# The first chunk's prologue reordered: x tiles first, norm chain in two parts, squares per pair of projections, sums of attention copied by ScalarE, second matrix quantised beside the first product

**Profile.** One profiled execution on the slowest core, in us unless ns is written; L12 is line 12 of the kernel. 1 busy time (PEld: TensorE's weight loads), 2 busy tenths in 40 slices (PEclk: granted clock), 3 DMA queues, 4 the chain that ended last, 5 costly groups with the idle time before them and its releaser, 6 DMA issues.

```text
span 3955.6 us, 81270 instructions; the slowest of 8 cores (3932.1 to 3955.6 us)
## 1 busy us (share of the span) xinstructions
PE 3651.8 (92%) x27580; PEld 1795.5 (45%) x27580; DVE 2081.4 (53%) x3169; ACT 2326.0 (59%) x5723; POOL 717.9 (18%) x1013
## 2 busy tenths in 40 slices
PE   2777987999999999999999999999999999999888
PEld 2333543445444454445444454445444454444433
DVE  2576555435662457526672457526573447624662
ACT  1775456754677547755677547755587547764131
POOL 2111132201330112201330122201230022200130
PEclk9556998999999999999999999999999999999999
DMA  7895579763335433362334524363334533352445
GB/s 187 185 262 182 149 156 169 167 229 102 130 116 171 170 105 137 113 229 99 134 116 152 187 100 143 115 216 110 130 122 139 192 108 134 114 207 93 149 143 202
DMA packets 101372, 599.86 MB, mean 152 GB/s; under 512 B 11588, under 2 KB 11636, under 8 KB 50800
## 3 DMA queue, kind: packets, MB, share of 16 engines
q1 hardware_dynamic: 81936, 507.59, 38.6%
q0 software_dynamic: 19040, 87.07, 9.8%
HBM read 601.95 MB, written 59.77 MB: 167 GB/s over the span
## 4 chain that ended last, share of the span: by engine, by line
PE 75%; DVE 11%; DMA 6%; issue 4%; ACT 2%; POOL 1%; DVEq 0%; ACTq 0%; POOLq 0%; SPq 0%
PE ps L624 11%; PE ps L474 11%; PE ps L510 11%; PE ps L641 10%; PE ps L305 6%; PE ps L288 6%; PE ps L545 5%; PE ps L271 4%; PE ps L343 3%; PE ps L489 3%; PE ps L593 2%; PE ps L529 2%; DMA ring<-wb 2%; DVE H L1161 1%; PE ps L478 1%
## 5 line engine op out<-in xcount | busy, mean ns | idle before, releaser
L713 ACT ACTIVATE E<-ps,mcols 128x512 bf16<-128x512 f32 x2048 | 1377.7, 684 | 512.2 <-PE ps L305 492.8
L474 PE MATMUL ps<-ring,xqT 128*128 128x512 fp8e4 x2048 | 486.5, 381 | 1.0 <-DVE rsT L1072 1.0
L510 PE MATMUL ps<-ring,H 128*128 128x512 fp8e4 x2048 | 473.7, 381 | 11.8 <-DMA ring<-w 11.8
L624 PE MATMUL ps<-H,ring 128*128 128x512 bf16 x2048 | 468.8, 383 | 0.0
L641 PE MATMUL ps<-ring,H 128*128 128x512 bf16 x2048 | 459.4, 379 | 0.0
L305 PEld LDWEIGHTS ps<-V,E 128*128 128x128 bf16 x8192 | 292.4, 102 | 308.9 <-issue 307.2
L305 PE MATMUL ps<-V,E 128*128 128x64 bf16 x8192 | 364.6, 200 | 68.9 <-DVE raw L922 67.6
L288 PE MATMUL ps<-qpk 64*128 64x512 bf16 x2048 | 406.0, 408 | 12.6 <-ACT E L713 10.1
L713 ACT ACTIVATION_READ_ACCUMULATOR E<-ps,mcols 128x1 f32 x2048 | 414.4, 202 | 0.0
L1460 DVE TENSOR_TENSOR H<-tmp 128x512 bf16<-128x512 f32 x256 | 177.0, 692 | 368.6 <-ACT tmp L889 368.5
L474 PEld LDWEIGHTS ps<-ring,xqT 128*128 128x128 bf16 x2048 | 200.9, 98 | 244.4 <-issue 4.5
(11 more groups left out here) (208 smaller groups left out, 4669.8 us busy)
## 6 DMA issues: line engine op xcount, KB each, us to landing
ring<-wb SPq DMA_DIRECT2D x334, 1024.0 KB, 5.3
ring<-w SPq DMA_DIRECT2D x192, 512.0 KB, 3.4
wb<-wc POOLq DMA_DIRECT2D x30, 1024.0 KB, 26.9
H<-wl SPq DMA_DIRECT2D x13, 2048.0 KB, 14.8
out<-xA POOLq DMA_DIRECT2D x32, 512.0 KB, 4.5
xA<-x POOLq DMA_DIRECT2D x28, 512.0 KB, 5.9
x<-wl SPq DMA_DIRECT2D x5, 2048.0 KB, 13.2
xA<-wl SPq DMA_DIRECT2D x4, 2048.0 KB, 19.6
```

What stands on the lines that cost most here:

```text
L474: e.matmul(ps[:], xqT[:, k * 512 + t * 128:k * 512 + t * 128 + 128], ring8[w % RING][:, k * 512:(k + 1) * 512], start=(k == 0), stop=False)
L510: ins = e.matmul(pss[i][:], hqT[p][:, fb * 256 + i * 128:fb * 256 + i * 128 + 128], ring8[w % RING][:, (fb % 8) * 512:(fb % 8) * 512 + 512 ...
L624: ins = e.matmul(ps[:], ring[w % RING][:, (fb % 4) * 1024 + k * 128: (fb % 4) * 1024 + k * 128 + 128], ymT[:, k * 512:(k + 1) * 512], star ...
L713: e.activation(out=E[:, es + 512 * a:es + 512 * a + 512], in_=Sps[2 * (s % 2) + a][:], func=AF.Exp, scale=1.0 / 32.0, bias=mcols[:, 2 * pr ...
```

**Starting point.**

| | PE | PEld | DVE | ACT | POOL |
|---|---|---|---|---|---|
| busy us of 3955.6 | 3651.8 | 1795.5 | 2081.4 | 2326.0 | 717.9 |

**Computes.**

```python
xn = _layernorm(x)                                    # x: (16, 2048, 1024) f32
x = x + attn0(xn, wq, bq, wu, bu) + ffn0(xn, w1, b1, w2, b2)
xn = _layernorm(x)
x = x + attn1(xn, ...) + ffn1(xn, ternary_weight, bias, act_scale)

def attn0(x, ...):                                    # queries are keys and values as well
    q = x @ wq.T + bq
    qh = q.reshape(16, b, s, 64)
    a = softmax(qh @ qh.T / sqrt(1024))               # per head group
    return (a @ qh).reshape(b, s, 1024) @ wu.T + bu

def bitlinear(x, w, b):                               # used twice in ffn0, gelu between, F = 4096
    x = x * rsqrt(mean(x * x) + 1e-5)
    xs = 127 / clip(max|x| per row, 1e-5);  xq = clip(round(x * xs), -128, 127) / xs
    ws = 1 / clip(mean|w| over the whole matrix, 1e-5);  wq = clip(round(w * ws), -1, 1) / ws
    return xq @ wq.T + b
# attn1: RWKV time mixing (k, v, r products, a scan over time, Wo, Wfk, Wfv, Wfr)
# ffn1: product with a ternary weight
```

**Patch.**

- The four tiles of x are loaded ahead of the parameter columns, each with a semaphore of its own. VectorE computes the statistics as tiles come; the ranges (`peaks`, `ln_range`) come later. GpSimd's norm chain is split: `ln_head` (scale and shift of the normalised tiles) runs first, the rest (`ln_chain`) after it, and the terms of b1 after both. The fill of zeros and the terms use ring buffers in place of E and V.
- ScalarE squares the projection per pair of columns, beside its evacuations. Transposes for V and the maxima alternate; the transposes for xq move behind the first attention steps.
- ScalarE copies attention's sums out of PSUM in chunk 0. VectorE runs `prep` without a place in the attention steps.
- The first product starts after 65 steps and after one transpose of normalised sums, for which VectorE has done preparation steps 0 to 28; steps 29 to 31 and the other three transposes lie beside the product. The last three loads of blocks are issued behind the first ring loads. Casts are issued at other points (one per second store, then four in the first product).

```diff
@@ -108,6 +108,8 @@
     PS = [st.enter_context(nc.psum_tensor(f"ps{i}", [128, 512], F32)) for i in range(8)]
     Dps, Sps, Aps = PS[0:3], PS[3:7], PS[7]
     b1rows = [tmp[:, 512 * i:512 * i + 1024].bitcast(BF16) for i in (3, 7)]
+    b1first = [xnT[:, 2048 * i:2048 * (i + 1)] for i in range(2)]
+    raw0 = [ring[2 + i][:, 2048:4096].bitcast(F32) for i in range(2)]
 
     def slot(i, n=1):
         return tmp[:, i * 512:(i + n) * 512]
@@ -142,7 +144,9 @@
     s_wq = [sem("s_wq0"), sem("s_wq1")]
     s_b1 = [sem(f"s_b1{i}") for i in range(2)]
     s_bp, s_bq, s_rs = sem("s_bp"), sem("s_bq"), sem("s_rs")
-    s_x0, s_x, s_out, s_bias, s_bs = (sem("s_x0"), [sem("s_x_0"), sem("s_x_1")], [sem("s_out0"), sem("s_out1")],
+    s_x0 = [sem(f"s_x0_{t}") for t in range(4)]
+    s_ln0, s_lnx, s_sq0 = sem("s_ln0"), sem("s_lnx"), sem("s_sq0")
+    s_x, s_out, s_bias, s_bs = ([sem("s_x_0"), sem("s_x_1")], [sem("s_out0"), sem("s_out1")],
                                       sem("s_bias"), sem("s_bs"))
     s_cast = {u: sem(f"s_cast{u}") for u in (WQ, WU, KVR, WO, FK, FV)}
     s_ld = [sem(f"s_ld{i}") for i in range(5)]
@@ -182,9 +186,21 @@
         now = (0 if u < 8 else u % 2 or lo >= 65) + more.get(u, 0)
         steps.append(range(lo, min(NGRP, lo + now)))
 
+    def stage_of(ld):
+        return {19: 0, 20: 1, 21: 3}.get(ld, ld % 5)
+
+    def stage_turn(ld):
+        return sum(stage_of(n) == stage_of(ld) for n in range(ld + 1))
+
+    def last_read(ld):
+        m, i = ld // 11, ld % 11
+        return 16 * m + (i if i < 3 else 5 + i) + 1
+
     XN_AT = {(0, 3): 0, (1, 0): 1, (1, 1): 2, (1, 2): 3}
     HT_AT = {0: 4, 1: 5, 3: 6, 4: 7}
     HEAD_AT = {2: [0], 3: [1], 4: [2], 5: [3, 4], 6: [5, 6], 9: [7], 10: [8], 11: [9], 12: [10]}
+
+    F1_AT = {(3, 3): (0, 1), (5, 3): (1, 0), (7, 0): (1, 1)}
 
     def sched(c, u):
         return steps[u] if c + 1 < NCH else range(0)
@@ -354,7 +372,10 @@
 
             if k == 0:
                 ps = take_s(("sqs", cc))
-                e.wait_ge(s_sq, 2 * (cc + 1))
+                if cc:
+                    e.wait_ge(s_sq, 2 * cc)
+                else:
+                    e.wait_ge(s_sq0, 8)
                 for pr in range(2):
                     for j in range(16):
                         i = e.matmul(ps[:, (pr * 16 + j) * 2:(pr * 16 + j) * 2 + 2],
@@ -451,16 +472,20 @@
         for t in range(4):
             xn_tr(0, t)
         q_proj(0, None)
-        for k in range(11):
+        for k in (0, 3, 1, 4, 2, 5, 6):
             head(0, k)
-        for s in range(NGRP):
+        for s in range(65):
             step(0, s)
-            if s in (20, 51):
-                m = s // 51
+            if 4 <= s < 8:
+                head(0, 3 + s)
+            if s == 40:
+                rs_tr(0)
+            if s in (18, 50):
+                m = s // 50
                 ps = take_bank(("tot", m))
                 e.wait_ge(s_ws, m + 1)
                 done["tot", m] = mark(e.matmul(ps[:, 0:1], bass.AP(cst, 8, [[16, 128], [0, 128]]), wsum[:, 16 + m:17 + m], start=True, stop=True))
-        rs_tr(0)
+        at_tr(0, 0, 0)
 
         for c in range(NCH):
 
@@ -477,7 +502,10 @@
                         e.wait_ge(s_b1[fb // 4], 16 * (c + 1))
                     done["f1", c, fb, t] = mark(e.matmul(
                         ps[:], rsT[:, t * 128:(t + 1) * 128],
-                        b1rows[fb // 4][:, (fb % 4) * 512:(fb % 4) * 512 + 512], start=False, stop=True))
+                        (b1rows if c else b1first)[fb // 4][:, (fb % 4) * 512:(fb % 4) * 512 + 512],
+                        start=False, stop=True))
+                    if c == 0 and (fb, t) in F1_AT:
+                        at_tr(0, *F1_AT[fb, t])
                 freed[w] = n["m"]
 
             cleared(e, ("an", c, 1, 1))
@@ -655,21 +683,31 @@
             for i in range(2):
                 e.dma_start(out=b1rows[i], in_=b1s.ap()[:, 2048 * i:2048 * i + 2048]).then_inc(s_b1[i], 16)
 
+        for t in range(4):
+            e.dma_start(out=xA[0][:, t * D:(t + 1) * D], in_=x_in[t]).then_inc(s_x0[t], 16)
         e.dma_start(out=cols[:], in_=pcols).then_inc(s_col, 16)
-        for t in range(4):
-            e.dma_start(out=xA[0][:, t * D:(t + 1) * D], in_=x_in[t]).then_inc(s_x0, 16)
-
-        for k in range(22):
-            if k >= 5:
-                m, i = (k - 5) // 11, (k - 5) % 11
-                e.wait_ge(s_stg, 16 * m + (i if i < 3 else 5 + i) + 1)
-            e.dma_start(out=stage[k % 5], in_=wl[8 * (k // 11) + (k % 11) % 8]).then_inc(s_ld[k % 5], 16)
+
+        def wl_load(k):
+            st_ = stage_of(k)
+            if stage_turn(k) > 1:
+                e.wait_ge(s_stg, max(last_read(n) for n in range(k) if stage_of(n) == st_))
+            e.dma_start(out=stage[st_], in_=wl[8 * (k // 11) + (k % 11) % 8]).then_inc(s_ld[st_], 16)
+
+        for k in range(19):
+            wl_load(k)
         first = {WQ: 2, WU: 2, KVR: 6, WO: 4, FK: 8, FV: 8}
         cast_of = {u: (WQ if u < WU else WU if u < KVR else KVR if u < WO else WO if u < FK else FK if u < FV else FV)
                    for u in range(W1)}
         for k, unit in enumerate(loads):
             if k < 2:
                 continue
+            if k == 2:
+                e.wait_ge(s_bq, 128)
+            if k == 6:
+                for n in range(19, 22):
+                    wl_load(n)
+            if k == 10:
+                e.wait_ge(s_an, 2)
             if k >= RING:
                 e.wait_ge(s_mm, freed[k - RING])
             if unit in cast_of and k < 80:
@@ -685,11 +723,9 @@
 
             c, pos = (k - 2) // NPASS, (k - 2) % NPASS
             if k == 5:
+                e.wait_ge(s_mm, done["q", 0, 7])
                 for i in range(2):
-                    e.wait_ge(s_pst[i], 16 * 9)
-                e.wait_ge(s_bx, 4)
-                e.wait_ge(s_bq, 128)
-                b1_load()
+                    e.dma_start(out=b1first[i], in_=b1s.ap()[:, 2048 * i:2048 * i + 2048]).then_inc(s_b1[i], 16)
             if pos == 53 and c + 1 < NCH:
                 e.wait_ge(s_kk, 32 * (c + 1))
                 b1_load()
@@ -713,10 +749,22 @@
                     e.activation(out=E[:, es + 512 * a:es + 512 * a + 512], in_=Sps[2 * (s % 2) + a][:],
                                  func=AF.Exp, scale=1.0 / 32.0, bias=mcols[:, 2 * pr + a:2 * pr + a + 1],
                                  accum_out=zc[:, zcol:zcol + 1]).then_inc(s_exp, 1)
+                if cc == 0 and s % 16 == 0 and s:
+                    raw_copy(s // 16 - 1)
+
+        def raw_copy(k):
+            e.wait_ge(s_av, 16 * (k + 1))
+            if k == 4:
+                e.wait_ge(s_bs, 48)
+            dst = raw0[k // 2][:, (k % 2) * 512:(k % 2) * 512 + 512] if k < 4 else raw[:, (k - 4) * 512:(k - 3) * 512]
+            e.activation(out=dst, in_=Aps[:], func=AF.Identity).then_inc(s_raw, 1)
 
         def xnb(cc, t):
             if t == 0:
-                e.wait_ge(s_lnB, cc + 1)
+                if cc:
+                    e.wait_ge(s_lnB, cc + 1)
+                else:
+                    e.wait_ge(s_lnx, 1)
             if t >= 2:
                 made(e, ("xn", cc, t - 2))
             elif cc >= 2:
@@ -738,8 +786,6 @@
         def squares(cc):
             k = bank["q", cc, 7]
             e.wait_ge(s_bank[k % 4], k // 4 + 1)
-            if cc == 0:
-                e.wait_ge(s_bq, 128)
             for pr in range(2):
                 e.activation(out=V[:, 2048 * pr:2048 * pr + 2048], in_=qpk[:, 2048 * pr:2048 * pr + 2048],
                              func=AF.Square).then_inc(s_sq, 1)
@@ -802,11 +848,20 @@
         e.activation(out=ewc[:], in_=ewc[:], func=AF.Exp, scale=-1.0).then_inc(s_ew, 1)
         for t in range(4):
             xnb(0, t)
+        def square(jj):
+            k = bank["q", 0, jj]
+            e.wait_ge(s_bank[k % 4], k // 4 + 1)
+            e.activation(out=vv[:, :, 2 * jj:2 * jj + 2, :], in_=qv[:, :, 2 * jj:2 * jj + 2, :],
+                         func=AF.Square).then_inc(s_sq0, 1)
+
         for jj in range(8):
             q_evac(0, jj)
-        squares(0)
-        for s in range(NGRP):
+            if jj:
+                square(jj - 1)
+        square(7)
+        for s in range(64):
             step(0, s)
+        raw_copy(7)
 
         for c in range(NCH):
             e.wait_ge(s_sa, c + 1)
@@ -815,6 +870,7 @@
                 e.wait_ge(s_fin, 8 * c)
             else:
                 e.wait_ge(s_bx, 4)
+                e.wait_ge(s_stg, max(last_read(n) for n in range(22) if stage_of(n) in (2, 4)))
             for un in range(32):
                 fb, t = un // 4, un % 4
                 kd = bank["f1", c, fb, t]
@@ -915,33 +971,36 @@
                 k = g // 8 - 1
                 pr, qr = k // 4, k % 4
                 e.wait_ge(s_av, 128 * cc + 2 * g)
-                if cc == 0 and g == 8:
-                    e.wait_ge(s_bs, 48)
                 if quarter_free(cc, pr, qr):
```

(202 more changed lines are left out.)

**After the run.** Change in run time: -1.1%.

The kernel after takes 3919.38 us (median of 4 runs) beside 3961.35 us for the kernel before (median of 4 runs here; the 3961.08 us given above is of three of them); the ratio is 0.9894, 95% interval 0.9875 to 0.9913: about 42 us or 1.1% faster. The median lies in the range given beforehand, 35 us above the forecast of 3884 us. In some runs of every kernel the cores of one die show a lower granted clock and take longer (4454.74 us in one run of the kernel after); all ratios are of the other runs. The spans of the profiled execution are 3896.2 to 3917.3 us, granted clock 0.953 to 0.956. The other seven chunks' time hardly changed: chunk 0's last product starts 39.9 us earlier than before, and the span ends 38.3 us earlier.

The account below looks back on a forecast made before the run. It took VectorE and the DMA engines to decide the first product's start, the other seven chunks being untouched. 82 us gained there, minus 10 on VectorE, plus 5 from casts made 77: 3961 - 77 = 3884 us, range 3845 to 3930.

Parts of the forecast that it names:

- The start: Before attention in the first chunk: first normalised tile at about 23 us, projection about 30 us earlier, attention near 62 us.
- The copies: In the first chunk's attention: 68.8 us of TensorE waiting for VectorE's copies become about 8 ScalarE copies of 0.7 us.
- The first product: First chunk's product with the first quantised matrix: starts at 285 us instead of 367.54 us, 82 us gained.
- VectorE beside the product: Beside the first product: the last three preparation blocks, late transposes and normalisations cost about 10 us on VectorE.
- Behind the product: After the first product: waits on transfers follow the casts, and two casts moved ahead give some 5 us back.
- The rival I had named: Prologue transfers bind: start moves little, waits after the product grow by more than was won, near 3985 us; no chance given.

**Why the prediction held its range and missed its size.**

I had forecast a gain of 77 us (82 us at the first product, 10 lost on VectorE, 5 given back by earlier casts), and 42 us were measured, with the stated range of 3845 to 3930 us holding 3919.38 us.

The main cause of the measured outcome: the first product starts 61.2 us earlier (attention starts 37.2 us earlier and takes 24.0 us less), and 21.3 us of that are lost again: 11.1 beside the product, where TensorE waits for VectorE, and 10.2 behind it, in waits for weights. From the first product on the transfers set the pace, and the casts above all, not the start. Two runs show this last part. With the eight casts moved from between the stores to behind them, the first product started 52 us earlier again and the kernel took the same time (ratio 0.9902 beside 0.9894). With 20 of the 30 casts left out of the kernel before, it became 42 us faster with its first product where it was, at 367.3 us.

How busy the transfers were can be read from the stretches of the kernel before and after, up to the end of the last long wait for a ring load (length, busy us of PE, PEld, DVE, ACT, POOL, then clock, DMA share, GB/s). Before:

```profile
0.00:101.00 101.00, 29.08 (x387) 27.00 (x387) 26.90 (x49) 16.86 (x25) 25.76 (x52) 0.95 0.69 183
101.00:367.00 266.00, 185.55 (x1323) 86.39 (x1320) 182.43 (x100) 178.21 (x512) 50.76 (x46) 0.51 0.82 219
367.00:470.00 103.00, 102.46 (x740) 55.78 (x741) 58.85 (x98) 57.86 (x118) 12.79 (x31) 0.97 0.54 139
470.00:688.00 218.00, 182.91 (x1445) 87.64 (x1443) 113.56 (x198) 120.00 (x308) 54.33 (x88) 0.93 0.82 163
```

After:

```profile
0.00:64.00 64.00, 26.29 (x355) 24.49 (x356) 30.71 (x45) 17.31 (x31) 23.84 (x50) 0.95 0.97 250
64.00:306.00 242.00, 184.15 (x1326) 85.60 (x1327) 149.02 (x76) 182.11 (x520) 45.73 (x39) 0.52 0.86 234
306.00:421.00 115.00, 104.52 (x766) 57.65 (x765) 79.04 (x118) 57.17 (x117) 22.99 (x42) 0.95 0.92 168
421.00:647.00 226.00, 185.66 (x1449) 88.53 (x1445) 115.17 (x202) 122.18 (x314) 53.76 (x88) 0.92 0.84 165
```

Length times DMA share, added up, gives 522 us of busy DMA engines in 688 us before and 566 us in 647 us after: the idle part fell from 166 to 81 us, and the busy part grew by 44 us. With the eight casts moved behind the stores the sum was 568 us in 649 us, as after. This sum describes and proves nothing by itself, for busy and idle time always add up to the length, and the busy part is no fixed amount of work. Length times GB/s gives 127 to 129 MB in all these kernels, yet with only the early start put on the kernel before the busy part was 520 us in 673 us, and with the whole change but its early norm chain it was 581 us in 676 us: there the idle part had fallen by 71 us, and the kernel was only 13 us faster. That the same bytes keep the engines busy longer when more transfers are in flight fits the longer landing times, but no run shows it.

Point by point:

- The start. I put the first normalised tile at 23 us and it came at 31.2. The reason was not x: its tiles took 7.3 us (median) to land, but the load of the parameter columns, now issued behind them, took 19.69 us, and VectorE stood 17.6 us for it in its program order, ahead of the statistics, to scale one constant (before: 1.9 us for that load, with 9.5 us of wait for x). The statistics ran from 23.2 us, GpSimd's short chain behind them. On two other cores of the same execution that load took 8.2 and 8.3 us, and the first tile came at 19.7 and 19.8 us. I put the projection 30 us earlier, waiting for its own weights: it was 28.8 us earlier (67.1 to 38.3 us), but it waited for the last tile's transposes, not for weights. Two errors cancelled. Attention started at 64.0 us where I said 62.
- The copies. I had 68.8 us of TensorE's waits replaced by eight copies of 0.7 us on ScalarE. Right: TensorE's idle time there fell to 1.3 us, and ScalarE's eight copies took 0.6 us each.
- The first product, the step that failed most. I said 285 us, it was 306.3. I had named stores and transfers as the limit but sized them too small, 23 us on top of an attention of 200 us by itself: a 512 KB store took 15.3 us (median) and up to 33.6 us to land, and VectorE waited 52.5 us for them (17.7 before, and 11.1 for another store). That the casts between the stores are the cause is shown: with the eight casts moved behind all stores the wait was 12.5 us and the first product started at 254 us. In that run attention took 191 us, so the 200 us was too long as well, and the two errors partly cancelled. Whether a store waits for its turn behind a cast in GpSimd's queue, or shares the 16 DMA engines with it and with the block loads, no run separates. That they share them is also what the Trainium skill says (DMA: Bandwidth & Descriptors, section "Issuing engines are not separate DMA queues"): DMAs of different issuing engines "will ultimately run on the same 16 DMA engines and interleave with each other". The DMA share of 0.99 to 1.02 in the stretches of 25 us from 125 to 250 us of the kernel after, with loads, stores and casts from two issuing engines, agrees, but does not tell the two causes apart.
- VectorE beside the product. I said about 10 us, and 11.1 were lost (61.2 us of lead at the first product, 50.1 at the second). The reason was not its work alone: VectorE stood 16.5 us for the second chunk's x tiles, which took 22.0 us to land (7.7 before), ahead of sums that TensorE needed. With those statistics moved from behind VectorE's 8th to behind its 18th piece of work beside the product, the second product started 9 us earlier (2 of them from an earlier first product) and the kernel was no faster. So the size was right, and its reason only in part.
- Behind the product, the second step that failed, by its sign. I gave 5 us back for two casts moved ahead; 10.2 us were lost (50.1 to 39.9 us), with a new wait of 25.42 us for a ring load. That the casts take this is shown: with 20 of 30 casts left out of both kernels, the lead stayed at 51.0 to 51.3 us over the same stretch. The rival I had named, that the transfers give back all that was won, held for the 52 us of the run with the casts moved and not for the change itself.

So 61.2 - 11.1 - 10.2 = 39.9 us, beside 82 - 10 + 5 = 77 forecast.

Which part of the change brought the gain? Only the early start, on the kernel before: 0.9969, 12 us, as the wait for VectorE's copies grew from 67.6 to 89.3 us. All but the early norm chain: 0.9968, 13 us. Both: 0.9894, 42 us. (Averaged over the eight cores it is 15 and 8 us beside 37.) The parts need each other: an earlier start is eaten by preparation that is bound to attention's steps, and preparation freed from them stays tied to the start, since its pass that scales and stores the first matrix waits for a sum that TensorE computes at step 18 of attention (VectorE idle for 12.9 us, DMA share 0.11 over 100 to 125 us).

The two sets of parts overlap (squares per pair and the order of the heads are in both), so 12 and 13 are not a sum of separate parts; together they would be 25 at most, against 42.

Open: how the 10 us behind the product divide among single loads, and why a start 21 us later cost 29 us at the end. The place of the sum at step 18 and the place of the columns' load were not tried.

**What to carry to other kernels.**

When a prologue prepares weights, follow the head start from one product to the next, before and after the change: it is kept only as far as the transfers behind it can follow. An earlier start of one product is not a gain by itself; one run here started it 52 us earlier for nothing. Busier DMA engines are no gain by themselves either; in one run their idle part fell by 71 us for a gain of 13. And where a long wait names one engine, look at what that engine's own order ties to the waiter: two half measures of 12 and 13 us made 42 together.

**What the runs showed of the hardware.**

- Landing times moved with what was in flight: a 44.5 KB load took 1.9 to 2.4 us ahead of the x tiles and 8.2 to 19.8 us behind them, by core; a 512 KB store 11.3 us (median) before, 15.3 after, 10.1 with no cast between; a cast of 1 MB 26.9 us before, 29.8 after and 45.4 (up to 124.0) when eight were issued in one go.
- The 16 KB load of the bias b1, eight rows of it, took 34.7 us before and 34.8 us after, issued behind large ones; it cost nothing once nothing urgent waited behind it.
- In attention alone TensorE's granted clock was 0.50, its 1.2 GHz level, from 100 to 300 us, though it was busy for 24.88 of 25 us from 100 to 125 us; ScalarE was busy for 24.28 of the same 25 us. In the first product, which began at 306 us, it was 0.79 (300 to 325 us) and then 1.00, and 0.86 from 350 to 375 us, where TensorE was busy for 17.21 of 25 us.
- Waits for weights cost clock as well: from the second matrix's product to the last product (421 to 754 us) TensorE was busy for 286.1 us at a mean granted clock of 0.93, and with 20 casts left out (418 to 700 us) it was busy for 272.3 us at 0.99, for the same products.
